# Gate and up weights with four neighbouring rows per partition, and token rows transposed by every fourth feature

**Profile.** One profiled execution on the slowest core, in us unless ns is written; L12 is line 12 of the kernel. 1 busy time (PEld: TensorE's weight loads), 2 busy tenths in 40 slices (PEclk: granted clock), 3 DMA queues, 4 the chain that ended last, 5 costly groups with the idle time before them and its releaser, 6 DMA issues. The chain is left out here.

```text
span 2173.2 us, 38786 instructions
## 1 busy us (share of the span) xinstructions
PE 1956.1 (90%) x15941; PEld 1714.1 (79%) x15941; DVE 1277.4 (59%) x1812; ACT 1147.0 (53%) x1249; POOL 433.0 (20%) x319
## 2 busy tenths in 40 slices
PE   4869999999978469999959889859999999999998
PEld 4869999999965269999947767548888888888886
DVE  6799988897756457777767133533424334243342
ACT  4699898887947445555533033234525345253451
POOL 2033222112122312222202301370101101011011
PEclk9979999999989779999979989969999999999999
DMA  6456655553212378888777321153424344243432
GB/s 252 157 205 201 196 186 180 166 174 31 73 51 83 131 232 251 250 248 251 196 241 238 100 78 73 71 156 110 138 97 140 99 123 136 96 140 105 126 107 98
DMA packets 166553, 325.28 MB, mean 150 GB/s; under 512 B 16107, under 2 KB 53099, under 8 KB 162272
## 3 DMA queue, kind: packets, MB, share of 16 engines
q1 hardware_dynamic: 148096, 287.56, 40.2%
q0 software_dynamic: 18336, 35.98, 7.9%
HBM read 227.23 MB, written 104.97 MB: 153 GB/s over the span
## 5 line engine op out<-in xcount | busy, mean ns | idle before, releaser
L795 PE MATMUL attn_acc<-heads_vals,gat_adj 128*128 128x99 bf16 x2048 | 284.8, 209 | 0.0
L2162 DVE TENSOR_TENSOR moe_w_lo<-moe_raw,moe_w_hi 128x2048 fp32r<-128x2048 f32 x64 | 146.8, 2294 | 234.0 <-ACT moe_w_hi L2119 234.0
L793 PE MATMUL attn_acc<-heads_vals,one_x 128*128 128x99 bf16 (+1 forms) x2048 | 239.9, 230 | 12.9 <-DVE one_x L707 9.1
L793 PE MATMUL attn_acc<-heads_vals,heads_mask 128*128 128x99 bf16 (+1 forms) x2048 | 239.2, 230 | 0.0
L2119 ACT CAST moe_w_hi<-moe_raw 128x2048 fp32r<-128x2048 f32 x64 | 122.1, 1908 | 207.1 <-PE moe_y_ps L2087 192.6
L660 ACT ACTIVATE heads_mask<-gat_s_row,heads_big_s 128x2048 fp8e4<-128x2048 f32 x104 | 197.8, 1990 | 31.7 <-PE attn_acc L795 31.7
L793 PEld LDWEIGHTS attn_acc<-heads_vals,one_x 128*128 128x128 fp8e4 x2048 | 197.7, 98 | 14.1 <-issue 13.7
L795 PE MATMUL attn_acc<-heads_vals,attn_below 128*128 128x99 bf16 x2048 | 204.3, 211 | 3.6 <-issue 3.5
L660 ACT ACTIVATE one_x<-gat_s_row,heads_big_s 128x2048 fp8e4<-128x2048 f32 x101 | 192.1, 1990 | 23.4 <-PE attn_acc L795 23.4
L173 PE MATMUL moe_h_ps<-moe_x_hi,moe_w_hi 128*128 128x512 f32 x512 | 200.5, 392 | 1.6 <-DVE moe_x_lo L2167 1.6
L174 PE MATMUL moe_h_ps<-moe_x_lo,moe_w_hi 128*128 128x512 f32 x512 | 200.4, 391 | 0.0
(11 more groups left out here) (360 smaller groups left out, 4760.4 us busy)
## 6 DMA issues: line engine op xcount, KB each, us to landing
moe_raw<-in_L_ffn_W_dram SPq DMA_DIRECT2D x64, 1024.0 KB, 5.2
sent<-all_zeros SPq DMA_DIRECT2D x10, 3084.0 KB
moe_wg<-in_L_ffn_w_gate_dram SPq DMA_DIRECT2D x23, 768.0 KB, 7.7
moe_wu<-in_L_ffn_w_up_dram SPq DMA_DIRECT2D x23, 768.0 KB, 10.0
moe_wd<-in_L_ffn_w_down_dram SPq DMA_DIRECT2D x23, 768.0 KB, 11.3
gat_s_row<-s_rows SPq DMA_DIRECT2D x16, 1024.0 KB, 6.4
sym_a<-in_adj_dram SPq DMA_DIRECT2D x32, 512.0 KB, 5.1
one_seq<-sent SPq DMA_DIRECT2D x23, 514.0 KB, 3.8
```

The source lines that it names most:

```text
L793: mm = pe.matmul(o[:, 0:first], mask[u][:, j, cols], both[:, 0:first], start=(j == 0 and b % 2 == 0), stop=(j == NT - 1), skip_group_check ...
L795: mm = pe.matmul(o[:, 3 * C1:6 * C1], second, both[:, 3 * C1:6 * C1], start=False, stop=(j == NT - 1), skip_group_check=True)
L2162: dve.tensor_tensor(w_lo[n % 2][:], raw[:, n % R], w_hi[n % 2][:], ALU.subtract).then_inc(w_low, 1)
```

**Old kernel.**

- median time of 3 runs: 2172.14 us
- lowest, highest: 2169.45, 2178.34 us
- the profiled execution: span: 2173.2 us
- TensorE busy (share of the span): 1956.1 us (90%)
- TensorE weight loads busy: 1714.1 us (79%)
- VectorE busy: 1277.4 us (59%)
- ScalarE busy: 1147.0 us (53%)
- DMA packets under 2 KB: 53099 of 166553
- gate weight, issue to landing (median of 23): 7.7 us
- up weight, issue to landing: 10.0 us
- down weight, issue to landing: 11.3 us

**Task.**

```python
x = x + _L0_gnn_ref(_layernorm(x), adj, ...)
x = x + _L0_ffn_ref(_layernorm(x)[None], gate_w, w_gate, w_up, w_down)[0]   # the change acts here
x = x + _L1_gnn_ref(_layernorm(x), adj, adj)
x = x + _L1_ffn_ref(_layernorm(x)[None], ...)[0]

# _L0_ffn_ref; w_gate, w_up: [8, 512, 384], w_down: [8, 384, 512]
g = jnp.einsum('th,ehi->tei', x, w_gate)
u = jnp.einsum('th,ehi->tei', x, w_up)
a = jax.nn.silu(g) * u
y = jnp.einsum('tei,eih->teh', a, w_down)
out = jnp.einsum('te,teh->th', cw, y)          # cw: weights of the two chosen experts
```

**Change tried.** A tensor of gate weights has 512 rows (features) of 384 float32. Before, partition q took rows q, 128 + q, 256 + q and 384 + q, four pieces of 1536 bytes that lie apart in DRAM. Now it takes rows 4q to 4q + 3, one piece of 6144 bytes. The up weights are fetched likewise. The down weights keep their form and their place behind the other two. So that the products pair the same features, group j of the transposed rows now has features j, j + 4, j + 8, ..., and the transpose reads its 128 columns at a step of 4 elements (16 bytes) in SBUF. Number and shapes of all instructions stay as they were.

```diff
                 def load_weights(p, r):
                     ex = sp.value_load(block_expert[0:1, bass.ds(p, 1)], min_val=0, max_val=E - 1)
-                    for dst, src in zip(raws[r], (w_gate, w_up, w_down)):
-                        sp.dma_start(dst[:], src[bass.ds(ex, 1), :, :].rearrange("a (k q) i -> q (a k) i", q=P)).then_inc(w_in[r], 16)
+                    for dst, src in zip(raws[r], (w_gate, w_up)):
+                        sp.dma_start(dst[:], src[bass.ds(ex, 1), :, :].rearrange("a (q k) i -> q (a k) i", q=P)).then_inc(w_in[r], 16)
+                    sp.dma_start(wd[r][:], w_down[bass.ds(ex, 1), :, :].rearrange("a (k q) i -> q (a k) i", q=P)).then_inc(w_in[r], 16)
...
                     for s in range(SB):
                         for j in range(KD):
-                            mm = pe.transpose(xT_ps[:, j, s * P:(s + 1) * P], x[:, SB * r + s, j * P:(j + 1) * P], k.ident[:])
+                            mm = pe.transpose(xT_ps[:, j, s * P:(s + 1) * P], x[:, SB * r + s, j:D:KD], k.ident[:])
                     mm.then_inc(turned, 1)
```

**Predicted.** The prediction took TensorE alone to set the pace in the mixture. From 2172.1 us it took 1 us for block 0's awaited fetch and 0 us for stepped loads, giving 2171 us, range 2165 to 2188 us.

**Effect.** About level: a run takes 0.42% more time than it did.

The changed kernel took 2181.43 us in the median (2177.50 to 2185.76 over 5 runs), the kernel before 2172.14 us (2169.45 to 2178.34 over 5). The ratio is 1.0042 with a 95% interval of 1.0027 to 1.0057: about 9 us slower, where 2171 us and "within 0.5%" had been forecast. The time lies inside the range of 2165 to 2188 us and within 0.5%, but it moved clearly beyond its noise, and the forecast had no reason for a move that way.

What follows compares the result with a forecast made beforehand.

Steps and rivals of the forecast that it cites:

- within 0.5%: Whole kernel: time stays within 0.5% of before, chance 0.74; faster by over 0.5% had 0.03, slower 0.23.
- larger fetch pieces were said to take nothing off the loop: Mixture loop: fetches run a block ahead, nobody waits, so cheaper gate and up fetches take nothing off.
- TensorE alone sets the pace: Middle of the first mixture, 900 to 1000 us: TensorE busy 100.00 of 100 us, DMA engines at 0.87.
- a stepped load is as fast as before, 0 us: Token-row loads for 184 transposes: reading one float32 in four costs nothing over 23 blocks; price called open.
- the 26 us named as the worst case: Transposes: loads lasting twice 141 ns no longer hide, 184 x 141 ns = 26 us more, 2197 us.
- the first fetch gives 1 us back: Block 0, last weight load to first cast: of 10.1 us waited, about 1 back, at most 2.
- The way to the other side that was named: Transposes on saturated TensorE: doubled load time adds 26 us, 2197 us; slower by over 0.5% had chance 0.23.

**Why the prediction failed: it looked at who waits for the fetch and not at who shares the DMA engines with it.**

**Main cause.** The change makes the kernel about 9 us slower (ratio 1.0042, interval 1.0027 to 1.0057) because the fetch pieces of 6 KB hold up the scatter-adds that share the DMA engines with them. VectorE waits for these adds before it copies the next token numbers, and behind that copy stand the weight split, the evacuation, the next adds and the next fetch; TensorE then waits for VectorE's hidden values of the next block. With the fetch half of the change alone the kernel was 0.40% slower, with 59.9 us of waiting before the token copy; with the transpose half alone 0.08% (interval -0.01 to 0.18). With the whole change but four token buffers, so that the wait is for adds one block older, the waiting was 0 and the time 0.9994 of before (0.9984 to 1.0005). With the token copy moved behind the split of the down weights, no buffer added, it was 1.0000 (0.9987 to 1.0013).

**The step that failed: larger fetch pieces were said to take nothing off the loop and were given no cost either, because the fetches run a block ahead and nobody waits for them.** The first half held: large pieces brought no gain, and with the wait out of the way the fetch half alone stood at 0.9997 of before. What failed is the cost, put at nothing without a reason. A transfer that nobody waits for can still hurt, because it shares the DMA engines with scatter-adds that somebody does wait for. These landed at 6.4 and 8.5 us after their issue before the change, and at 7.9 and 9.8 us with the large pieces when nothing fed back. The packets account for the size: while the second scatter-add is served, the two queues go one for one, a piece of 6 KB takes 248 ns where one of 1.5 KB took 65, and 8 packets per engine and scatter-add make an estimated 1.5 us. For the first scatter-add this count is argued and not shown, and the landings of kernels with equal pieces scatter by up to 1.3 us.

**The step that TensorE alone sets the pace, since it is busy for 100.00 of 100 us: true before, and no measure of the slack.** The token copy started between 0.06 and 1.2 us after the adds had landed, in half of the blocks within 0.25 us. TensorE's 13.63 us per block and the ring's round were nearly equal, and the busy share showed only the one in front. The waits had the hint: the token copy waited for GpSimd's count twice, 0.5 us in all. A wait that ends at once in 20 blocks and has begun to show in 2 belongs to a ring at its edge. After the change blocks 1 to 6 still ran at TensorE's pace, then rounds went up to 14.99 us. Blocks 1 to 21 took 8.6 us more than before, 6.5 us of it over TensorE's own new step.

**The step that a stepped load is as fast as before, 0 us: wrong, by a small term.** A load of 128 float32 at a step of 16 bytes takes 211 ns instead of 141, and eight transposes 1.14 us instead of 1.03. Over 21 blocks that is 2.1 us by the measured block times, under a tenth of the 26 us named as the worst case, since loads of 211 ns at one transpose per 143 ns largely overlap. That worst case took loads of 141 ns to hide under 129 ns of transpose each, which they didn't do even before. In the changed kernel the longer step is covered by the ring: blocks 1 to 21 take as long without it. A step of 8 bytes costs as much (209 ns).

**The step that the first fetch gives 1 us back: not shown.** From the issue of the down weights to the first cast 9.6 us passed instead of 10.1. But kernels with the old pieces took 9.7 to 10.2 us for this and those with large ones and the same order of issue 9.2 to 10.2 us, so the half microsecond doesn't stand out.

**The way to the other side that was named** (a slow load on the saturated engine, 26 us) was the wrong one. The range held the time by luck: the 9 us come from contention and a ring of waits, and the range had been widened for the load.

**Still open:** why all three weights in 6 KB pieces cost 0.53% where two cost 0.40% though the adds landed alike (the intervals overlap), why the whole change with the down weights fetched first cost 0.58% though its first scatter-add landed 1 us sooner, and why 3 KB pieces took 0.23% in the runs and only 1.3 us in the profiled execution.

**What to carry to other kernels.**

Before you make a transfer more efficient, list who else uses the DMA engines in that stretch and who waits for them: larger pieces in one queue made the packets of the other wait longer here, though bandwidth was left over (the DMA share fell from 0.87 to 0.77 while the time rose). A saturated engine says nothing about how far the next ring of waits is behind; compare the landing of each awaited transfer with the start of what waits for it. If that is under a microsecond, put the wait behind the work that doesn't need it, or give it one more buffer, before touching the traffic.

**What the runs showed of the hardware that I had not expected.**

- Weight loads of 128 float32 per partition took 141 ns at neighbouring elements, 209 ns at a step of 8 bytes and 211 ns at a step of 16 bytes: two elements per 16 bytes are as slow as one. The Trainium skill, "SBUF — State Buffer", section "Door 1: The DMA port swizzle", has lines of 16 bytes in which two hits suffice for full bandwidth. By that rule the step of 8 bytes should be free; the trace doesn't agree for weight loads.
- While a scatter-add of 2 KB packets and a fetch of 6 KB pieces were both under way, the two queues shared the DMA engines by count, not by bytes: 20 of each started per half microsecond.
- With fetches in larger pieces and nothing waiting for the adds, the three weights landed at 6.6 to 7.6, 9.1 to 10.1 and 10.5 to 11.6 us in five kernels, against 7.1 to 8.2, 9.2 to 10.1 and 10.5 to 11.5 us in four with pieces of 1.5 KB: the last of them no sooner, though the time per byte fell a little (1.5 KB in 65 ns, 6 KB in 248 ns).
- TensorE's return to 2.4 GHz came 3.1 us after the first product in the kernel before (after 14.5 us of idleness), 5.7 us in the one with the rows split first (after 11.5 us) and 6.1 us in the one with the stepped loads alone (after 14.7 us). The first block took 15.2 us in the first of these and 16.4 and 16.7 us in the others, so work that was moved forward by 2.9 us came out only 1.8 us ahead.
